# A decoder layer with routed experts: row numbers of each expert tile in a place of their own, loaded at another point of SyncE's order

### Which function is being tuned?

```python
x = x + attn(layernorm(x)); x = x + xattn(layernorm(x), ctx)
x = x + _L0_ffn_ref(layernorm(x), ...)

def _L0_ffn_ref(x, router_w, router_b, w1, b1, w2, b2):
    logits = jnp.einsum('bsd,de->bse', x, router_w) + router_b
    top1 = jnp.argmax(softmax(logits), axis=-1)
    out = jnp.zeros_like(x)
    for i in range(8):
        h = jnp.einsum('bsd,df->bsf', x, w1[i]) + b1[i]      # 256 -> 2048
        a, g = jnp.split(h, 2, axis=-1)
        y = jnp.einsum('bsh,hd->bsd', a * jax.nn.sigmoid(g), w2[i]) + b2[i]   # 1024 -> 256
        out = out + jnp.where((top1 == i)[..., None], y, 0.0)
    return out
```

### Which lines change?

The tile ids_now gets a place for each of the 23 tiles instead of four that are used in turn. The load of the row numbers of tile t+4 moves from the end of SyncE's tile t to its beginning, ahead of the weights issued there. It waits for the gather of tile t to have landed and no longer for the scatter of tile t. Gather and scatter read the row numbers by tile. The number of loads, gathers and scatters and their sizes stay as they are.

```diff
--- before.py
+++ after.py
@@ -1531,7 +1531,7 @@
         b1r = sb("b1r", [P, BDEPTH, 2 * HID], BF16)
         b2s = sb("b2s", [P, BDEPTH, C])
         idle = sb("idle3", [P, 2])
-        ids_now = sb("ids_now", [P, DEPTH, 2], I32)
+        ids_now = sb("ids_now", [P, NT, 2], I32)
         xhigh = sb("xhigh", [P, 2, KC, ET], F32R)
         xlow = sb("xlow", [P, 2, KC, ET], F32R)
         sig = sb("sig", [P, 2, PAIR, ET])
@@ -1622,11 +1622,12 @@
                     sp.dma_start(b1r[0:B1_PIECES, par, :], rows[bass.ds(e, 1)].rearrange("a k n -> (a k) n"))\
                         .then_inc(bias_in[par], 16)
 
-            def load_ids(t, slot):
+            def load_ids(t):
+                slot = t % DEPTH
                 place = SLOT_OF[t]
                 row = sp.value_load(tile_rowi[0:1, place:place + 1], min_val=0, max_val=E * REGION - ET)
                 k = halves(t)
-                sp.dma_start(ids_now[:, slot, 0:k], ids[bass.ds(row, k * P), :].rearrange("(p k) a -> p (k a)", k=k))\
+                sp.dma_start(ids_now[:, t, 0:k], ids[bass.ds(row, k * P), :].rearrange("(p k) a -> p (k a)", k=k))\
                     .then_inc(ids_in[slot], 16)
 
             sp.wait_ge(b1_stored, 32)
@@ -1638,7 +1639,7 @@
             for i in range(2):
                 sp.wait_ge(scattered[i], SCATTERED * (B // 2 + 1))
             for t in range(DEPTH):
-                load_ids(t, t)
+                load_ids(t)
             third = expert(2)
             sp.wait_ge(rows_cleared, 1)
             load_bias(0, first)
@@ -1651,6 +1652,9 @@
                 load_piece(2, third, i)
 
             def tile(t, slot, par):
+                if exists(t + 4):
+                    sp.wait_ge(xs_in[slot], gathered(t))
+                    load_ids(t + 4)
                 if exists(t + 2):
                     e = expert(t + 2)
                     load_piece(t + 2, e, KC)
@@ -1661,9 +1665,6 @@
                 sp.wait_ge(y_done, t + 2)
                 if exists(t + 3):
                     load_bias(t + 3, later)
-                if exists(t + 4):
-                    sp.wait_ge(y_stored[par], stored(t))
-                    load_ids(t + 4, slot)
 
             tiles(tile)
             for t in (NT - 2, NT - 1):
@@ -1686,7 +1687,7 @@
                 for half in range(halves(t)):
                     nc.gpsimd.indirect_dma_start(
                         out=xs[:, slot, half, :], out_offset=None, in_=tokens[:, :],
-                        in_offset=bass.IndirectOffsetOnAxis(ap=ids_now[:, slot, half:half + 1], axis=0),
+                        in_offset=bass.IndirectOffsetOnAxis(ap=ids_now[:, t, half:half + 1], axis=0),
                         bounds_check=B * N - 1, oob_is_err=False).then_inc(xs_in[slot], 16)
 
             def bias_x2(t, slot):
@@ -1704,7 +1705,7 @@
                 for half in range(halves(t)):
                     nc.gpsimd.indirect_dma_start(
                         out=out.rearrange("b n c -> (b n) c"),
-                        out_offset=bass.IndirectOffsetOnAxis(ap=ids_now[:, slot, half:half + 1], axis=0),
+                        out_offset=bass.IndirectOffsetOnAxis(ap=ids_now[:, t, half:half + 1], axis=0),
                         in_=ys[:, slot % 2, half, :], in_offset=None,
                         bounds_check=B * N - 1, oob_is_err=False).then_inc(y_stored[slot % 2], 16)
```

### What did one profiled run look like?

How to read it: one execution, slowest core, us unless ns; L and a number is a source line. 1 busy time by engine, 2 the same in 40 slices (tenths; PEclk the granted TensorE clock), 3 DMA queues, 4 the chain that set the end, 5 groups by cost and what they waited for, 6 DMA issues and landing times. The chain is left out here.

```text
span 1220.6 us, 21256 instructions
## 1 busy us (share of the span) xinstructions
PE 1089.2 (89%) x7718; PEld 914.7 (75%) x7718; DVE 842.3 (69%) x1517; ACT 585.0 (48%) x1000; POOL 634.0 (52%) x527
## 2 busy tenths in 40 slices
PE   4999689999899989998999999915999999999887
PEld 2655457877777778687787888705999999999666
DVE  4599447778648877568785444464888779778776
ACT  1254423545515445423555455304666666666663
POOL 6258207667538584567584133243356455545443
PEclk9999899999999999999999999956999999999999
DMA  8533301111120101301111111018456656655772
GB/s 190 149 125 122 101 20 45 48 31 48 32 67 22 38 22 47 55 11 32 43 34 42 42 48 39 19 52 314 178 207 256 240 181 251 256 213 180 259 265 72
DMA packets 94020, 134.09 MB, mean 110 GB/s; under 512 B 40929, under 2 KB 75444, under 8 KB 88029
## 3 DMA queue, kind: packets, MB, share of 16 engines
q1 hardware_dynamic: 78813, 111.68, 28.0%
q0 software_dynamic: 15104, 21.06, 6.3%
HBM read 111.50 MB, written 23.91 MB: 111 GB/s over the span
## 5 line engine op out<-in xcount | busy, mean ns | idle before, releaser
L1802 DVE TENSOR_TENSOR wlow<-wraw,whigh 128x2048 fp32r<-128x2048 f32 x69 | 158.5, 2297 | 5.8 <-ACT whigh L1900 5.8
L1900 ACT ACTIVATE whigh<-wraw 128x2048 fp32r<-128x2048 f32 x69 | 132.4, 1919 | 38.2 <-DMA wraw<-in_L_ffn_w 38.2
L2014 PE MATMUL psH<-xhigh,whigh 128*128 128x256 f32 x512 | 147.4, 288 | 2.8 <-DVE xlow L1808 1.4
L2014 PE MATMUL psH<-xlow,whigh 128*128 128x256 f32 x512 | 145.8, 285 | 0.0
L2014 PE MATMUL psH<-xhigh,wlow 128*128 128x256 f32 x512 | 145.8, 285 | 0.0
L1392 PEld LDWEIGHTS psD<-vo,pT 128*128 128x128 f32 x1024 | 123.9, 192 | 24.2 <-issue 20.5
L1392 PE MATMUL psD<-vo,pT 128*128 128x128 f32 x1024 | 134.1, 278 | 6.9 <-issue 5.2
L1679 POOL TENSOR_TENSOR idle<-e_less 128x1 f32<-128x1 f32 x42 | 49.6, 1180 | 168.7 <-DMA ids_now<-ids 92.4
L746 ACT ACTIVATE pT<-psA 77x512 f32<-77x512 f32 x128 | 76.0, 593 | 70.6 <-PE psA L1374 68.0
L702 ACT ACTIVATE o2T<-psA 128x512 f32<-128x512 f32 x64 | 38.2, 597 | 141.8 <-PE psA L1402 141.2
L474 POOL TENSOR_TENSOR ve<-mv,eps 128x2 f32<-128x2 f32 x32 | 6.2, 194 | 188.5 <-DVE mv L986 120.3
(11 more groups left out here) (269 smaller groups left out, 2890.0 us busy)
## 6 DMA issues: line engine op xcount, KB each, us to landing
wraw<-in_L_ffn_w SPq DMA_DIRECT2D x69, 1024.0 KB, 7.9
tokens<-out_rows POOLq DMA_DIRECT2D x32, 256.0 KB, 6.7
kT<-k_cols SPq DMA_DIRECT2D x16, 308.0 KB, 2.9
vo<-v_rows SPq DMA_DIRECT2D x16, 308.0 KB
xb<-in_x SPq DMA_DIRECT2D x32, 128.0 KB
b2s<-in_L_ffn_b SPq DMA_DIRECT2D x23, 128.0 KB
k_cols<-qT SPq DMA_DIRECT2D x4, 616.0 KB
v_rows<-pT SPq DMA_DIRECT2D x4, 616.0 KB
```

Of the source, the lines that this page charges most:

```text
L1802: tt(wlow[k][:, i, :], wraw[k][:, i, :], whigh[par][:, i, :].bitcast(F32), ALU.subtract)\
L1900: nc.scalar.activation(whigh[par][:, i, :], wraw[k][:, i, :], ACT.Copy).then_inc(w_high[i], 1)
L2014: ins = mm(psH[:, q % 2 * PAIR + c, part, :], lhs, rhs, start=i == 0, stop=i == len(passes) - 1)
```

### How fast was the old version?

| what | before |
|---|---|
| median of 3 runs | 1223.67 us (1221.33 to 1224.47) |
| the profiled execution's own time | 1222.31 us |
| its span in the profile | 1220.6 us |
| mean granted TensorE clock | 0.977 |
| PE, DVE, ACT, POOL busy over the span | 89%, 69%, 48%, 52% |
| PE busy in 1000 to 1050 us (big tiles) | 50.00 us |
| PE busy in 1150 to 1200 us (small tiles) | 41.30 us |
| loads of row numbers (ids_now<-ids) | 23, to landing 1.7 / 4.2 / 9.7 us (min / median / max) |
| loads of a weight piece (wraw), 1 MB each | 69, median 7.9 us to landing |

### What happened to the run time?

New time over old: 0.9884, so faster.

The changed kernel took 1209.58 us (median of 4 runs, 1207.13 to 1209.7) against 1223.16 us for the one before (1221.33 to 1224.47): a ratio of 0.9884, with a 95% interval of 0.9869 to 0.9899. In the two profiled executions the spans are 1220.6 and 1208.0 us, 12.6 us apart, and the traces can be laid side by side for those 12.6.

What follows compares the result with a forecast made beforehand. TensorE was taken to bound the first sixteen tiles, the row-number ring the small ones; four small tiles falling from 55.4 to 48.4 us, at 12.1 each, gain 7 us: 1216.7 us, range 1214.0 to 1220.5.

Steps and rivals of the forecast that it cites:

- that ring: Small tiles after 1131 us: scatter, landing, row numbers, gather, bias_x2, finish, next scatter; GpSimd waits 27.2 us in all for row numbers.
- the big tiles gain nothing: First sixteen expert tiles: bound by TensorE, busy throughout a 50 us stretch, so earlier row numbers buy nothing there.
- 19 slots in SBUF: The only thing the change was said to add; the count of loads stays.
- GpSimd stands in a ring: Small tiles: GpSimd waits for row numbers four times, up to 8.4 us each; TensorE feels it as 6.4 us.
- SyncE stands in the same ring: Small tiles: the next weights are issued late, and ScalarE waits 11.3 us for them.
- the row numbers are loaded about a tile earlier and the gather follows at once: Small tiles: landing and load leave the ring, and weights are issued right behind y_done.
- the four small tiles could gain 8.2 us at most: Four tiles taking 55.4 us together would take 47.2 at 11.8 each; 12.1 each, 48.4, was taken, gaining 7 us.
- The floor: 11.8 us a tile, from the next tile, without a gather behind its scatter, VectorE busy for 10.61 of it.
- DMA would move little more than the 303 GB/s reached before: Small tiles: 250 GB/s times 14.8 us moved in 12 us needs some 308 GB/s, about the 303 reached.
- The way to a slower kernel: Weights and gathers issued together crowd each other until tiles all take 14.8 us: 1230 us; chance of slower 0.03.

### Why the prediction had the direction right and the size wrong

The forecast was 1216.7 us, 7 us gained; 13.6 us were gained. The main cause is the one forecast: in the small tiles each tile had to wait for the scatter of the tile before to land, then for a 0.5 KB load of row numbers, then for the gather, before its own rows could be finished. From the end of one finish to that of the next (tiles 16 and 17) that ring took 14.29 us. With the load freed from the scatter, tiles 16 to 19 take 44.92 us in place of 55.47. That is 10.55 of the 12.6 us between the two profiled executions.

Step by step:

1. That the big tiles gain nothing, since TensorE never waits there: wrong by 2.0 us. TensorE is busy all the time in both kernels, but 15 steps took 262.52 us before and 260.55 after. The enlarged ids_now pushes the tensors behind it, among them the split tokens (xhigh, xlow) that the hidden layer's matmuls read, 160 bytes up in SBUF. The kernel before with only that declaration enlarged took 260.53 us for the same steps and was 0.16% quicker as a whole; the changed kernel with those tensors at their old addresses took 262.87. "19 slots in SBUF" were counted as free; they were not neutral. A busy engine is no proof that its work can't get shorter.

2. That GpSimd stands in a ring through the landing of the scatter and the load of row numbers: right, by the trace of the kernel before. With only a wait of the gather for the scatter's landing put into the changed kernel, it took 1216.63 us, which loses about half of the gain. In the one profiled execution of that run (1213.79 us) a single tile was held up, the one behind the last big tile, at 14.79 us; the next three took 11.2 us each. So landing alone did not hold those three; in the kernel before, landing and load in series did, with scatters that also landed later (5.5 to 6.8 us from their issue until the load was free, against 2.5 to 5.5 us until the gather was). Where the slower executions of that run lose the rest is not shown.

3. That SyncE stands in the same ring, so that weights come late: right that they do, but the effect is small. With SyncE's wait put back and row numbers early, ScalarE waited 9.6 us for weights, and tiles 16 to 19 took 45.95 us, 1.0 more than in the changed kernel. In the kernel before, ScalarE's 11.3 us of waiting must then have been mostly hidden behind GpSimd's. No run has late row numbers with early weights, so that the row numbers carry the other 9.5 us follows from this run and the trace of the ring, not from a run of its own.

4. That the row numbers are loaded about a tile earlier and the gather follows at once: both happen, but the earlier place of the load isn't needed. With a place for each tile and the load left at the end of SyncE's tile, the kernel took 1210.54 us, a ratio of 0.9889 to the 0.9884 of the whole change. It is the wait for the scatter that had to go.

5. That the four small tiles could gain 8.2 us at most, taken as 7 with 12.1 us a tile: this term was mis-sized by the most. The four tiles took 11.23 us on average, 44.92 in all where 48.4 were forecast, so 3.5 us more came out. The floor had been read from tile 20 of the kernel before, at 11.8 us, as a tile without the wait. But tile 20 is not tiles 16 to 19 without a wait: it has no gather behind its scatter. VectorE in the changed kernel, first in tile 18, then in tile 20, shows where they differ:

```profile
1153.93 2.31 DVE L1803 TENSOR_TENSOR wlow<-wraw,whigh 128x2048 fp32r<-128x2048 f32 x1
...
1156.83 2.85 DVE L1803 TENSOR_TENSOR wlow<-wraw,whigh 128x2048 fp32r<-128x2048 f32 x1
...
1161.30 0.42 DVE L1824 TENSOR_TENSOR gated<-psH,sig 128x256 f32<-128x256 f32 x1 [0.62 <-ACT sig L1920]
```

```profile
1176.40 2.87 DVE L1803 TENSOR_TENSOR wlow<-wraw,whigh 128x2048 fp32r<-128x2048 f32 x1
...
1179.86 2.28 DVE L1803 TENSOR_TENSOR wlow<-wraw,whigh 128x2048 fp32r<-128x2048 f32 x1
...
1184.33 0.42 DVE L1824 TENSOR_TENSOR gated<-psH,sig 128x256 f32<-128x256 f32 x1 [1.20 <-ACT sig L1920]
```

GpSimd's bias_x2 in the same two tiles:

```profile
1157.51 2.77 POOL L1698 TENSOR_TENSOR xs<-xs,b2s 128x256 f32<-128x256 f32 x1
```

```profile
1177.06 2.80 POOL L1698 TENSOR_TENSOR xs<-xs,b2s 128x256 f32<-128x256 f32 x1
```

In both tiles one subtraction of weights on VectorE meets bias_x2 and takes 2.85 us instead of 2.28; bias_x2, 0.73 us alone, takes 2.8. With a gather ahead of bias_x2 it is the third subtraction, without one the second, and VectorE then waits 1.20 us instead of 0.62 for ScalarE. That this shift makes the 0.57 us between 11.23 and 11.80 is argued from the traces and was not tried by itself. A tile with a gather bears it out: with bias_x2 put ahead of the gather in the kernel before, the second subtraction of tile 18 took 2.85 us, VectorE then waited 1.19 us for ScalarE, and the tile took 11.78 us. The Trainium skill (SBUF — State Buffer, "SBUF: two separate sides") says that VectorE and GpSimd share a pair of SBUF ports as an exclusive lock, which also an operation of VectorE with two SBUF inputs takes against a GpSimd operation that reads SBUF. The trace agrees in part: bias_x2 starts 0.7 us after the subtraction and ends 0.6 us after it, as if it had waited, but the subtraction, which started first, is 0.57 us longer too, where by the Trainium skill only the later one waits.

6. That DMA would move little more than the 303 GB/s reached before: also too low. The changed kernel moved 320 to 334 GB/s in three of the four tiles, at a share of 0.87 to 0.89, and no wait for weights is left. The extra 0.3 us a tile that this limit had been given was not there.

7. The way to a slower kernel, loads and gathers crowding each other up to 14.8 us a tile, did not come about. Scatters do take longer to land (median 6.5 us against 4.1), row numbers do not (2.0 in both), and no engine waits for either in the small tiles.

The sum closes: 3.5 us of the small tiles and 2.0 of the big ones beyond the forecast, 0.1 us from the other parts of the trace, and 1.0 us by which the medians lie further apart than the profiled spans make 6.6 us, the distance from 7.0 to 13.6.

One reason first given for the ring was also too narrow: that it acts because finish waits for bias_x2, which stands behind the gather. With bias_x2 put ahead of the gather in the kernel before, tiles 16 to 19 still took 55.03 us. The scatter then stood behind the gather, so the ring stayed closed, and TensorE waited up to 4.7 us for late tokens. The late load itself is the cause, not the instruction that happens to stand behind it.

What stays open: why the matmuls of the hidden layer are about 1% shorter with their operands 160 bytes further on. The runs show that place decides it, but not which property of the place, nor which of the moved tensors.

### What carries over to other kernels?

A slot that a load and a later store share ties the load to the landing of that store; where the data is small, a place for each tile lets the load drop its wait for the store, and here that was worth about 10 us of 1223. Look at whether the ring runs through two DMAs in series: here a load of 0.5 KB cost 2 us or more behind scatters that had held it back 5.5 to 6.8 us from their issue. Don't take the floor of a stage from a tile that differs in any instruction from the ones to be sped up, and when a tensor is enlarged, expect the ones declared behind it to move: compare with a run that only moves them.

### What did the runs show of the hardware?

The place of operands in SBUF changed the pace of matmuls by about 1%: 17.53 against 17.70 us for a big tile of some 148 matmuls, 280 or 281 against 283 ns for two of the three passes of the hidden layer and 283 against 285 for the third, in all kernels with the one place and in none with the other, at a granted clock of 1.00.

In the kernel before, a load of row numbers took about 2 us whether it was of 0.5 KB (2.0 us, median of the seven) or of 1.0 KB (1.8 us, median of the sixteen), and the quickest scatter landed in 2.1 us. The Trainium skill (DMA: Bandwidth & Descriptors, "Anatomy of one DMA — SWDGE (gpsimd) path") gives a fixed cost of about 2.0 us for a DMA issued by GpSimd, most of it the confirmation that the last byte has landed; the quickest scatter, at 2.1 us, agrees with it. Over all 39 the median was 4.1 us in the kernel before and 6.5 us in the changed one.

An add of one column on GpSimd took 2.17 us when it started 0.16 us behind a subtraction of 2.28 us on VectorE, and 0.18 to 0.20 us with none beside it.
